# The last stage's second weights kept on chip and addressed by a register, with the first loads and the last normalisation rearranged

### Which function is being tuned?

```python
x = _layernorm(x + attn0(x))        # 16 heads, causal
x = _layernorm(x + moe0(x))         # 8 experts, top 2, relu, hidden 256
x = _layernorm(x + attn1(x))        # 16 heads, with biases
# last stage: 15 experts, top 3, and a shared expert for every token
h = jnp.einsum('td,efd->etf', xt, fc1_w) + fc1_b[:, None, :]
xh, g = (h[..., :F], h[..., F:])                                   # F = 128
a = jax.nn.gelu(g, approximate=False) * xh * geglu_mult[:, None, :]
yexp = jnp.einsum('etf,edf->etd', a, fc2_w) + fc2_b[:, None, :]
y = jnp.einsum('etd,te->td', yexp, comb)
x = _layernorm(x + y + ys)                                         # ys: shared expert
```

### What was edited?

Five things change.

1. The table in DRAM is split. Each page loads first weights and first biases only (128 x 258 values). The second weights and biases of all 15 experts (W2B, 128 x 15 x 256) are loaded once into QK1, after the attention's last use of it. TensorE and VectorE read the page's expert number into a register and address W2B by it.
2. The ring of weights has 12 slots in place of 7. QK1 no longer holds pages, so the pages lie in the xp and W buffers of the expert stage before: seven slots, free once that stage's last page is kept.
3. At the start VectorE clears all of QK0, GpSimd the rest. The first load of X is put after the stacking of batch 1.
4. The last norm: GpSimd keeps only the power, VectorE adds the epsilon and normalises in place of ScalarE.
5. plan() gets separate parameters for more phases. The lags keep their values; TensorE's modelled durations are multiplied by 1.04, and a few modelled durations and latencies change.

```diff
-WCOLS = (5 * D + 2, 4 * D + 2)
+WCOLS = (5 * D + 2, 2 * D + 2)
-RW1, RX1, RY1 = 7, 8, 4
+RW1, RX1, RY1 = 12, RX + RW, 4
...
-            add(t - 4.0, "SP", 0.45, 2.4, "load_xT", a, after=[("v", a - 2), ("qk", a - 2)])
+            add(t - PRM["xT"], "SP", 0.45, 2.4 if a < 2 else 4.0, "load_xT", a, after=[("v", a - 2), ("qk", a - 2)])
...
-            add(t, "SP", 2.03, PRM["l_stack"], "stack", a, u, after=[("qk_lo", a)] + [("scores_T", a - 2, h) for h in heads])
+            add(t, "SP", 2.03, PRM["l_stack"] if a else 7.0, "stack", a, u, after=[("qk_lo", a)] + [("scores_T", a - 2, h) for h in heads])
...
-        add(5 + 18 * i, "SP", 0.5, 2.4, "load_x", i, after=[("stack", 2 * i, 1)])
+        add(PRM["ld"][0] + PRM["ld"][1] * i, "SP", 0.95 if i == 0 else 0.5, 6.0, "load_x", i, after=[("stack", max(1, 2 * i), 1)])
...
+        W2B = flat(1)[:, 0:E1 * 2 * D].rearrange("p (e c) -> p e c", e=E1)
...
+            def load_w2():
+                sp.wait_ge(tab_copied.sem, 3 * DMA)
+                sp.wait_ge(st_ps.sem, st_ps.all(NA - 2))
+                sp.dma_start(W2B, w2tab).then_inc(w2_back.sem, DMA)
...
             def stack(a, u):
                 if a < 2:
-                    sp.wait_ge(cleared.sem, (2, 4, 7, 10)[c])
-                    if c < 2:
-                        sp.wait_ge(cleared_dve.sem, c + 1)
+                    sp.wait_ge(cleared.sem, 1 + 3 * c)
+                    if c == 0:
+                        sp.wait_ge(cleared_dve.sem, 2)
...
-                sp.dma_start(w_of(n)[:, 0:WCOLS[L]], (w0_in, wtab)[L][bass.ds(e, 1)].rearrange("o p c -> (o p) c"))\
+                sp.dma_start(w_of(n)[:, 0:WCOLS[L]], (w0_in, w1tab)[L][bass.ds(e, 1)].rearrange("o p c -> (o p) c"))\
...
                 elif ring:
-                    sp.wait_ge(st_ps.sem, st_ps.all(NA - 2))
+                    sp.wait_ge(y_kept.sem, y_kept.all(F1_FROM - 1))
...
             def inverse_std(k, q):
+                if last_norm(k, q):
+                    pool.wait_ge(var_ready.sem, var_ready.all(q - NB))
+                    pool.tensor_tensor(r[:, 1, :], r[:, 0, :], half[:, 0, :], ALU.pow).then_inc(powered[k].sem, 4)
+                    return
...
+            def expert(n):
+                g = page_group(n)
+                j = n - FIRST_PAGE[g]
+                if j == 0:
+                    pe.wait_ge(tab_moved[g].sem, DMA)
+                return pe.value_load(tabrow[0:1, g, j:j + 1], min_val=0, max_val=E1 - 1)
...
             def fc1(n):
+                if n >= F1_FROM:
+                    experts[n] = expert(n)
             def fc2(n):
+                    w = [W2B[:, bass.ds(experts[n], 1), 0:D].rearrange("p o d -> p (o d)")]
+                if n == F1_FROM:
+                    pe.wait_ge(w2_back.sem, DMA)
...
+            def normalise(k, q):
+                if not last_norm(k, q):
+                    return
+                dve.wait_ge(powered[k].sem, powered[k].all(q))
+                for blk in range(2):
+                    z = X[:, 2 * (q % NB) + blk, :]
+                    dve.tensor_scalar(z, z, mv[:, k, q, blk, 0:1], rstd[:, k, q, 1, blk:blk + 1], ALU.subtract, ALU.mult)\
+                        .then_inc(normed[k].sem, 1)
...
             def activate(n):
+                experts[n] = expert(n)
...
-            for c in (0, 1):
-                dve.memset(QK[c][0:96, :, :, :].bitcast(F32), 0.0).then_inc(cleared_dve.sem, 1)
+            dve.memset(QK[0][:, :, 0, :].bitcast(F32), 0.0).then_inc(cleared_dve.sem, 1)
+            dve.memset(QK[0][0:96, :, 1, :].bitcast(F32), 0.0).then_inc(cleared_dve.sem, 1)
```

More of the change, by code:

```diff
@@ L148 @@
 PRM = {"l_stack": 5.06, "l_max": (5.57, 6.14), "l_x": (4.85, 6.34), "l_w": (8.42, 5.14), "l_y": (4.15, 4.52),
[L149 to L152, removed]
+       "period": (21.0, 14.82, 14.82), "first": (2.46, 2.46, 2.46, 2.46), "lag_s": (4.5, 4.5, 4.5, 4.5),
+       "step_s": (0.75, 0.75, 0.75, 0.75), "lag_t": (5.0, 5.0, 6.12, 6.12), "step_t": (0.55, 0.55, 0.99, 0.99),
+       "lag_o": (1.6, 1.6, 1.96, 1.96), "v": (1.23, 1.23, 1.23, 1.23), "lag_r": (5.2, 5.2, 5.2, 5.2),
+       "pre": (9.66, 11.19), "pre_w": (0.05, 7.9), "gap": 17.83, "f0": (32.99, 32.99), "f0_step": (3.12, 3.12),
[6 rows of a table added]
+       "shift": (0.0, 0.0, 0.0, 0.0, 0.0, 0.0, 0.0, 0.0, 0.0, 0.0, 0.0, 0.0, 0.0, 0.0, 0.0, 0.0, 0.0, 0.0, 0.0, 0.0, 0.0, 0.0, 0.0, 0.0, 0.0, 0.0, 0.0, 0.0, 0.0, 0.0, 0.0, 0.0),
+       "ld": (30.0, 18.0, 60.0, 80.0, 190.0, 780.0), "clear": (20.0, 9.0)}
 def plan():
@@ L160, in add @@
     def add(due, on, busy, tail, name, *x, after=(), bank=None, frees=None):
-        steps[(name,) + x] = (due, on, busy, tail, after, bank, frees)
+        steps[(name,) + x] = (due, on, busy * (PRM["pe"] if on == "PE" else 1.0), tail, after, bank, frees)
     P = PRM["period"]
@@ L166, in norm @@
     def norm(kind, q, t, after):
-        add(t, "DVE", 0.73, 0.1, "stats", kind, q, after=after)
-        add(t + 1.0, "POOL", 1.4, 0.1, "inverse_std", kind, q, after=[("stats", kind, q)])
-        add(t + 2.2, "ACT", 0.9, 0.1, "normalise", kind, q, after=[("inverse_std", kind, q)])
+        last = kind == 1 and q >= NB
+        add(t, "DVE", 0.85 if last else 0.73, 0.1, "stats", kind, q, after=after)
+        add(t + PRM["norm"][0], "POOL", 0.76 if last else 1.4, 0.1, "inverse_std", kind, q, after=[("stats", kind, q)])
+        add(t + PRM["norm"][1], "DVE" if last else "ACT", 0.5 if last else 0.9, 0.1, "normalise", kind, q, after=[("inverse_std", kind, q)])
     def attention(a, t):
         L, b = a // NB, a % NB
+        ph = a // 8
+        qk, mx, wv, pj, rt = [PRM[k + ("", "1")[L]] for k in ("qk", "max", "wv", "pj", "rt")]
         S = (0.35, 0.245)[L]
         if L == 0:
-            add(t - 4.0, "SP", 0.45, 2.4, "load_xT", a, after=[("v", a - 2), ("qk", a - 2)])
+            add(t - PRM["xT"], "SP", 0.45, 2.4 if a < 2 else 4.0, "load_xT", a, after=[("v", a - 2), ("qk", a - 2)])
         else:
@@ L180, in attention @@
         x = [("load_xT", a), ("load_consts",)] if L == 0 else [("x_T_keep", a), ("load_later",)]
[L181 to L186, removed]
+        add(t + qk[0], "PE", 0.87, 0.25, "qk", a, after=x + [("stack", a - 1, 0), ("stack", a - 1, 1)], bank="M")
+        add(t + qk[1], "ACT", (0.64, 0.95)[L], 0.1, "qk_hi", a, after=[("qk", a)])
+        add(t + qk[2], "DVE", (0.72, 0.9)[L], 0.1, "qk_lo", a, after=[("qk_hi", a)], frees="M")
+        add(t + PRM["v"][ph], "PE", 0.44, 0.25, "v", a, after=x + [("weigh_V", a - 3, 3)], bank="M")
+        add(t + PRM["v"][ph] + 0.6, "ACT", 0.4, 0.1, "v_keep", a, after=[("v", a)], frees="M")
+        t += PRM["first"][ph]
         for u in range(2):
             heads = range(8 * u, 8 * u + 8)
-            add(t, "SP", 2.03, PRM["l_stack"], "stack", a, u, after=[("qk_lo", a)] + [("scores_T", a - 2, h) for h in heads])
-            t += PRM["lag_s"][L]
+            add(t, "SP", 2.03, PRM["l_stack"] if a else 7.0, "stack", a, u, after=[("qk_lo", a)] + [("scores_T", a - 2, h) for h in heads])
+            t += PRM["lag_s"][ph]
             for h in heads:
@@ L194, in attention @@
                     frees=("S0", "S1")[h % 2])
[L195 to L201, removed]
+                t += PRM["step_s"][ph]
+            add(t + mx[0], "DVE", (0.68, 0.6)[L], 0.1, "max_neg", a, u, after=[("row_max", a, h) for h in heads] + [("max_T", a - 1, u)])
+            add(t + mx[1], "PE", 0.25, 0.25, "max_T", a, u, after=[("max_neg", a, u), ("max_rows", a - 1, u)], bank="M")
+            add(t + mx[2], "ACT", 0.38, 0.1, "max_keep", a, u, after=[("max_T", a, u)], frees="M")
+            add(t + mx[2], "ACT", 0.66, PRM["l_max"][L] if a else 5.0, "max_rows", a, u, after=[("max_keep", a, u)])
+            e = t + PRM["lag_t"][ph]
+            t -= PRM["lag_s"][ph]
             for h in heads:
@@ L212, in attention @@
-        t = e + PRM["lag_o"][L]
+                    add(e + wv[1], "ACT", 0.4, 0.1, "keep_O", a, g, after=[("weigh_V", a, g)], frees="O")
+        t = e + PRM["lag_o"][ph]
         for blk in range(2):
-            add(t + 1.0 * blk, "PE", 0.44, 0.25, "O_T", a, blk, after=[("keep_O", a, g) for g in range(4)] + [("O_back", a - 1)],
+            add(t + pj[0] * blk, "PE", 0.44, 0.25, "O_T", a, blk, after=[("keep_O", a, g) for g in range(4)] + [("O_back", a - 1)],
                 bank="N")
-            add(t + 1.0 * blk + 0.5, "DVE", 0.62, 0.1, "O_norm", a, blk, after=[("O_T", a, blk)], frees="N")
@@ L217, in attention @@
-        t += 2.2
+            add(t + pj[0] * blk + 0.5, "DVE", 0.62, 0.1, "O_norm", a, blk, after=[("O_T", a, blk)], frees="N")
+        t += pj[1]
         add(t, "PE", 0.22, 0.25, "O_back", a, after=[("O_norm", a, 0), ("O_norm", a, 1), ("proj", a - 1)], bank="N")
         add(t + 0.3, "ACT", 0.4, 0.1, "O_back_keep", a, after=[("O_back", a)], frees="N")
-        add(t + 0.8, "PE", 0.44, 0.25, "proj", a, after=[("O_back_keep", a), ("residual_bias", a)] + [("load_x", i) for i, (lo, hi) in enumerate(X_PIECES) if lo <= a < hi],
```

(98 more changed lines are left out.)

41 lines of the change are left out of this document (24 added, 17 removed), and 6 rows, old and new, of the table PRM.

### What did one profiled run look like?

One profiled execution on the slowest core, in us unless ns is written; L12 is line 12 of the kernel. 1 busy time (PEld: TensorE's weight loads), 2 busy tenths in 40 slices (PEclk: granted clock), 3 DMA queues, 4 the chain that ended last, 5 costly groups with the idle time before them and its releaser, 6 DMA issues.

```text
span 1115.2 us, 22964 instructions
## 1 busy us (share of the span) xinstructions
PE 919.1 (82%) x7486; PEld 770.1 (69%) x7486; DVE 666.4 (60%) x2161; ACT 559.4 (50%) x1352; POOL 457.0 (41%) x743
## 2 busy tenths in 40 slices
PE   2899999499999977797999988799898999987700
PEld 1788888388888866666788865576666888876600
DVE  2557676366543555786765566788775565565631
ACT  1164655255655435565757645567566554344301
POOL 8000100027400057457200066514776027777775
PEclk9699999789999979798999978899999999999955
DMA  4365666835467443244677323433445589898311
GB/s 81 77 111 127 136 135 135 158 75 161 98 180 182 95 68 65 43 91 90 96 187 178 86 51 58 66 43 60 80 91 175 162 250 303 252 285 238 92 57 49
DMA packets 111510, 138.47 MB, mean 124 GB/s; under 512 B 12036, under 2 KB 85794, under 8 KB 111394
## 3 DMA queue, kind: packets, MB, share of 16 engines
q1 hardware_dynamic: 100002, 114.97, 44.8%
q0 software_dynamic: 10240, 20.99, 7.0%
q10 hardware_dynamic: 1152, 1.05, 0.4%
HBM read 70.25 MB, written 42.48 MB: 101 GB/s over the span
## 4 chain that ended last, share of the span: by engine, by line
PE 43%; POOL 21%; DMA 13%; issue 9%; DVE 6%; SPq 5%; ACT 2%; ACTq 0%; POOLq 0%; DVEq 0%
POOL G L844 10%; POOL xs L828 7%; PE bank_O L1083 5%; DMA QK<-parts 5%; PE bank_N L1175 5%; PE bank_FH L1163 4%; PE bank_S L1038 3%; PE bank_S L1034 3%; DMA QK<-mrow 3%; PE bank_T L1061 3%; PE bank_T L1065 3%; PE bank_S L1036 3%; PE bank_T L1063 2%; DMA G<-yd,ypos 2%; SPq L694 2%
## 5 line engine op out<-in xcount | busy, mean ns | idle before, releaser
L1249 DVE TENSOR_REDUCE mp<-bank_S 128x3 f32<-128x384 f32 (+1 forms) x512 | 303.2, 618 | 142.0 <-PE bank_S L1038 98.2
L901 ACT ACTIVATE P<-bank_T 128x384 f32<-128x384 f32 (+1 forms) x512 | 261.8, 543 | 101.4 <-PE bank_T L1065 64.0
L844 POOL DMA_INDIRECT G<-yd,ypos x160 | 155.3, 971 | 72.2 <-issue 51.8
L828 POOL DMA_INDIRECT xs<-X,ypos x160 | 155.3, 971 | 49.2 <-issue 47.0
L777 POOL TENSOR_TENSOR rstd<-mv,half 128x2 f32<-128x2 f32 x64 | 12.9, 201 | 308.7 <-DVE mv L1302 308.3
L1083 PE MATMUL bank_O<-P,V 128*32 128x256 f32 (+1 forms) x2048 | 125.4, 363 | 8.9 <-ACT P L901 7.1
L1034 PE MATMUL bank_S<-QK 96*128 96x256 f32 x512 | 116.2, 324 | 19.9 <-DVE mp L1249 9.1
L1061 PE MATMUL bank_T<-QK 128*128 128x256 f32 x512 | 111.0, 316 | 6.2 <-ACT P L901 5.9
L1036 PE MATMUL bank_S<-rmat 128*128 128x256 f32 x256 | 92.0, 359 | 23.2 <-DMA QK<-parts 20.4
L1034 PEld LDWEIGHTS bank_S<-QK 96*128 96x128 f32 x512 | 80.6, 201 | 38.8 <-DVE mp L1249 23.3
L1038 PE MATMUL bank_S<-QK 96*128 96x128 f32 (+1 forms) x512 | 104.8, 293 | 0.0
(11 more groups left out here) (166 smaller groups left out, 1718.1 us busy)
## 6 DMA issues: line engine op xcount, KB each, us to landing
QK<-parts SPq DMA_DIRECT2D x192, 128.0 KB
QK<-wtab SPq DMA_DIRECT2D x76, 257.0 KB, 3.6
W<-w_in SPq DMA_DIRECT2D x46, 321.0 KB, 3.7
QK<-xs SPq DMA_DIRECT2D x38, 256.0 KB, 4.2
yd<-P SPq DMA_DIRECT2D x38, 256.0 KB, 4.1
xs<-zeros SPq DMA_DIRECT2D x17, 512.0 KB, 7.8
xp<-xs SPq DMA_DIRECT2D x22, 256.0 KB, 3.7
yd<-yb SPq DMA_DIRECT2D x22, 256.0 KB, 3.1
```

The source lines that it names most:

```text
L828: pool.indirect_dma_start(xs[g % 2], bass.IndirectOffsetOnAxis(ypos[L][:, 2 * b + blk, k:k + 1], 0), X[:, 2 * b + blk, :], None).then_inc( ...
L844: pool.indirect_dma_start(G[i][:, blk, k, :], None, yd[g], bass.IndirectOffsetOnAxis(ypos[L][:, 2 * b + blk, k:k + 1], 0))\
L901: act.activation(P[:, (h // 4) % 2, h % 4, 0:n], bank[("T0", "T1")[h % 2]][:, 0:n], ACT.Exp, scale=SCALE)\
L1249: dve.tensor_reduce(mp[:, a % 2, 0:n, h], bank[("S0", "S1")[h % 2]][:, 0:n * w] .rearrange("p (a c) -> p a c", a=n), AX.X, ALU.max).then_i ...
```

### How long did it take before?

| what | value |
|---|---|
| time, median of 3 runs | 1115.37 us (1113.06 to 1117.6) |
| the profiled execution's own time | 1117.01 us |
| its span | 1115.2 us |
| TensorE busy, whole span | 919.1 us (82%) |
| GpSimd busy, whole span | 457.0 us (41%) |
| GpSimd share of the chain that ended last | 21% |
| weight loads of the last stage | 76, of 257.0 KB each |
| three of them issued by SyncE, from 876.88 us; a single one | 2.62 us; 0.36 us |
| last gather of the first ten batches begins | 1045.69 us |
| first gather of the last six batches begins | 1051.45 us |

### What did the forecast say?

It took the last stage as bound by TensorE until about 970 us, then GpSimd's gathers, and attention by throughput. Savings of 4.5, 4, 1 and 4 us less 4 us for register reads gave about 1106; predicted 1105 us, 1087 to 1123.

### What happened to the run time?

New time over old: 1.0411, so slower.

| | before | after |
|---|---|---|
| median | 1114.63 us, 10 runs (1110.79 to 1119.04) | 1160.47 us, 10 runs (1152.44 to 1165.79) |
| ratio, 95% interval | | 1.0411 (1.038 to 1.0443), slower |
| profiled execution, its span | 1117.01, 1115.2 us | 1169.23, 1166.6 us |

The profiled execution after lies about 9 us above the median, so stretches of its trace show the loss a little too large.

The account below looks back on a forecast made before the run.

Parts of the forecast that it names:

- The order of the steps: Planner's step order throughout the kernel: old lags under changed order could add to the slower outcome; no size given.
- the sum: Whole kernel: 1115.4 - 4.5 - 4 - 1 - 4 + 4, about 1106 us; the +4 is register reads, 0.1 us per first-group page.
- The strongest way to the other side: Last stage: register reads don't hide, 0.5 us on each of 44 pages, gathers 22 us later, about 1124 us; slower 0.21.
- the rival: Last stage, first 44 pages: unhidden register reads cost TensorE 0.5 us each, kernel about 1124 us; slower 0.21.
- Halved weight loads: Last stage, second group of pages: DMA share is high where TensorE idles 5.5 us in 30; 4 us saved.
- GpSimd's shorter share of the last norm: Last stage: three small operations leave GpSimd, about 0.75 us a batch with gaps, 4.5 us over the last six batches.
- The shorter last norm: End of the last stage: the last norm takes less time, 1 us saved.
- The start: Kernel start: shorter clearing frees stacking copies about 3 us sooner; 4 us with X's first load moved, carried to the end.

### Why was the prediction wrong?

**The cause.** The kernel became 46 us slower (1160.5 for 1114.6) because five numbers of the planner changed with it. The planner is greedy: of the steps that can start soonest it takes the one that is due first, and the lags, hand-set distances between due times, were left as they were. With the new numbers it put 902 of TensorE's 1935 steps in other places. The kernel before with these numbers, and of the rest of the change only a wait of VectorE for its first rows, took 1162.9 us; the changed kernel, with that wait, and with the numbers put back took 1124.3. Three of the numbers, each tried alone in the kernel before, moved 569 to 708 steps and cost 24 to 26 us. They don't add up: these three would make 75, and all five cost 48. The old lags fit one set of model numbers, and a change to that set, even toward the truth, moves hundreds of steps.

How the new order loses the time is seen in the traces, not isolated step by step. Up to the end of attention TensorE does the same 6435 products in 37 us more: it is idle for 13 us more and busy for 24 us more. The waits are short, and the clock falls behind them: in one place TensorE idled 2.8 us in twelve, and its granted clock was 0.80 in the last four of these, then 0.50 and 0.85 for four microseconds each. Over attention it was busy 108 us at the lower clock where it had been 71. The same six products took 1.28 us in one place at 0.50 and 0.80 us in one at 1.00, so this is by estimate 14 of the 24 us.

Step by step:

- *The order of the steps.* This is the step that failed. I added up savings on top of an order that I took as unchanged, "carried to the end since attention is bound by throughput", and the sum has no term for the order. The diff shows the changed inputs of the planner, and I gave them half a sentence ("the changed order of steps under old lags could add to it") and no price. Attention ended 37 us later in the trace with exactly the same 6435 products, and the new order by itself cost 48 us. The early start was not lost on the way where the order was put back: attention then ended 9 us earlier than before, in single traces.
- *The strongest way to the other side.* I named TensorE's register reads of each page's expert number, 0.5 us on each of the first 44 pages, 22 us in all. With fixed addresses in place of the reads the kernel took 1155.1 us, against 1160.5 with intervals that overlap. The first 44 pages took 89 us in place of 97 in single traces: 0.18 us a page, where I counted 0.1 in the sum and 0.5 in the rival. That is a size too small by 4 us, not the failure.
- *Halved weight loads, 4 us where TensorE idles in the second group.* This was wrong. I read the DMA share of 0.89 beside an idling TensorE as a cause. The first group's 44 pages in four kernels, by windows (the second number is the length, then come TensorE's busy time and products; the last three are the granted clock, the DMA share and GB/s); before:

```profile
871.00:955.00 84.00, 80.47 (x522) 72.94 (x521) 49.52 (x149) 40.60 (x100) 35.08 (x46) 1.00 0.85 259
```

  After:

```profile
909.00:1006.00 97.00, 91.41 (x572) 80.22 (x571) 55.57 (x155) 44.18 (x107) 38.72 (x49) 1.00 0.59 178
```

  The kernel before with the five numbers alone, so with the full weight loads:

```profile
904.00:994.00 90.00, 89.16 (x578) 81.40 (x577) 54.06 (x158) 44.23 (x107) 38.70 (x49) 1.00 0.83 249
```

  The changed kernel without register reads, so with halved loads in nearly the same order:

```profile
903.00:992.00 89.00, 88.16 (x572) 80.48 (x572) 53.28 (x155) 43.90 (x106) 38.50 (x49) 1.00 0.65 193
```

  In nearly the same order, a share of 0.83 and one of 0.65 give 90 and 89 us, with TensorE busy for all but a microsecond of both. The second group's 32 pages, where TensorE idles and where I had counted the 4 us, in the same two kernels, first with the full loads and then with the halved ones:

```profile
1007.00:1084.00 77.00, 60.66 (x364) 53.14 (x362) 47.02 (x153) 29.67 (x76) 59.32 (x77) 0.98 0.77 216
```

```profile
1007.00:1084.00 77.00, 58.83 (x352) 51.19 (x351) 53.28 (x182) 26.28 (x66) 60.23 (x65) 0.98 0.61 173
```

  Both take 77 us, with the share at 0.77 and at 0.61. Halving the loads saved nothing that these traces show.
- *GpSimd's shorter share of the last norm, 0.75 us a batch, 4.5 us over the last six batches.* The size was right. From the first gather of the last six batches to the last gather it took 49.2 us before (1051.45 to 1100.64) and 45.5 after; five norms lie between, so 0.74 us each. The chain after, its first and last gather of the six (start, duration, what):

```profile
1105.94 1.07 POOL G L883
...
1151.45 0.95 POOL G L883
```

  For the ten batches before them I counted on earlier pages, since the six batches' first gather "already came late". That was misread. In the trace before, the last page store was issued at 1042.93 us and landed 2.4 us later, and GpSimd was in its own queue until 1050.8 us, with the last gathers of the ten batches and three batches' norms:

```profile
1042.93 0.36 SPq L732 DMA_DIRECT2D yd<-P  x1
...
1050.59 0.19 POOL L782 TENSOR_TENSOR rstd<-rstd 128x2 f32<-128x2 f32 x1
1051.45 1.08 POOL L844 DMA_INDIRECT G<-yd,ypos  x1 [0.67 <-issue]
```

  So the pages were ready and GpSimd was the limit there. In the changed kernel it is the other way round, because the pages end later: with the five numbers put back the last store was issued at 1058.8 us, and GpSimd stood 13.89 us before the first gather of the six, as its timeline shows:

```profile
1061.61 1.01 POOL L883 DMA_INDIRECT G<-yd,ypos  x1 [13.89 <-DMA yd<-P]
```

- *The shorter last norm, 1 us at the end.* It did not show: from the start of the last gather to the end of the span it took 14.6 us before and 15.2 after.
- *The start, 3 us from the clearing and 1 us from the first load of X.* The first part came: in the trace the stacking copies go at 6.99 us for 9.97, and the product behind them at 22.53 for 25.50. The wait for the transposed input is 12.54 us for 12.58, so the load of X had not been in its way. With the five numbers put back attention ended 9 us earlier than before, more than these 3 us. Which part gave the rest was not isolated.

**What stays open.** With the five numbers put back, and so the order of attention, the kernel is still 0.9% above before, all of it in the last stage, 264 us for 248: its first 44 pages took 92 us for 84, and its last 32 took 78 for 68. With and without the reads these two stretches took 97 and 89 us, and 81 and 77, in single traces, so the reads can be 12 us of it there, while the medians of those two kernels differ by 5. The rest, among it the order of the last stage's steps, which the deeper ring of weights and the other buffers changed too, was not taken apart. Which moved steps in attention cost the time was not traced either. Nor is it known what retuned lags would give.

### What carries over to other kernels?

Where a planner writes the order, its modelled durations and latencies are part of the program: a diff that touches them has changed the kernel everywhere, and the first thing to count is how many steps moved. Put the old model numbers back when only one stage is to change, or expect to tune the lags again; a better number under old lags can cost more than the stage has to give. A high DMA share beside an idle engine is not yet a wait: ask whether the engine ever waited for a load. And a gap in a queue is not yet lateness: look at what the engine did in it (here three norms) and at when its input landed.

### What did the runs show that was not expected?

A single modelled duration, 0.2 us in place of 0.4 for one small step, cost 25 us of 1116 on the chip with the same instructions in another order (and one early wait of VectorE more), and three unrelated numbers cost nearly the same (24, 25 and 26 us). A read of an expert's number into a register took 0.30 us in TensorE's queue, yet taking out all 76, and VectorE's 76, changed the median by 5 us only.
